# Two-layer graph attention on one Trainium2 core: five statements moved in the instruction streams of SyncE, VectorE and ScalarE

## The chip, the core and the metric

The kernel runs on one core of one Trainium2 chip. The metric is the device time of the whole program in microseconds (us). Each engine of the core runs its own list of instructions in the order in which it was written: TensorE (PE in the profile, with its weight loads as PEld), VectorE (DVE), ScalarE (ACT), GpSimd (POOL) and SyncE (SP, which here issues every DMA). The engines meet only at semaphores: an instruction that waits holds up everything behind it on its own engine.

## The reference

Input `x` is 128 graphs of 64 nodes with 768 features, and `adj` holds the edges. Two layers follow each other. Cut to what is computed:

```
h = relu(layernorm(x))
x = x + L0(h, adj)
h = relu(layernorm(x))
x = x + L1(h, adj)

L0: q, k, v = h@Wq + bq, h@Wk + bk, h@Wv + bv          # 6 heads of 128
    probs = softmax(q k^T / sqrt(128) + (adj ? 0 : -9e15))
    ctx @ Wf + bf,   ctx = probs v

L1: h_a = feat @ W_a ; th = tanh(h_a)                  # 12 heads of 64
    attn = leaky(th.w_src + (th.w_dst)^T), masked by adj, softmax
    out  = elu(attn h_a + b)
    gate = sigmoid(feat @ H_w^T + H_b)
    gate * out + (1 - gate) * feat
```

All values are float32. The kernel reaches that precision with float16 matrix products: each operand is split into a high and a low float16 part, and three products (high-high, high-low, low-high) are summed.

## The kernel before, in words

**Tiling.** Four graphs are worked on at a time, as two tiles (t = 0, 1) of 128 rows, two graphs each. There are 32 such groups. Everything of a group stays on the core between its load and its store.

**Rounds.** The function `steps` calls `one(i, now, mid, last, nxt)` on every engine. In round i, group i goes through layer 0 (`now`), group j = i - 1 through the first part of layer 1 (`mid`), and group p = i - 2 through its end (`last`), while the rows of group i + 1 are normalised (`nxt`). Rounds 0, 1, 2 are written out, rounds 3 to 30 are a loop, rounds 31 to 33 are written out again. `second` is round 1. Because three groups are in flight, the order of the statements in `one` is the schedule of each engine.

**One round on TensorE.** Q columns of group i in two halves (L779, into `pair_att`; the first half is interleaved with leftover pieces of the previous output product, L1033), attention of group p for tile 0 (`attend`, L795), K columns half 0, attention for tile 1, K columns half 1 (L779), V of tile 0, scores (L878), V of tile 1, the projection `project_h` of group j for both tiles and its gate for tile 0 (all L753), the context of group i (L894), the gate of tile 1 with the small products `logit_operands` (L919, L923) in it, the `logits` (L940), and seven products of the output projection (`form_product`, L1033).

**The parts that the change touches.**
- SyncE: `first_probabilities` (L603) turns the probabilities of tile 0 of group j by DMA transposes, at the end of each round. In round 1 the stores of four quarters of the weight `WF`, high and low part (`store_form`, L617), stand ahead of it.
- VectorE, rounds with `mid`: `biased_columns(1, ...)` (L1261) adds the bias to the second half of Q and frees `pair_att1`, on which `attend(1)` of TensorE waits (semaphore `q_ready`). `low_part(1, ...)` (L1257), twice, forms the low part of group j's normalised rows, and waits for ScalarE's `normalise` (L1885, semaphore `full_made1`).
- VectorE, rounds with `last`: `output_min(1, p)` (L1311) takes min(o, 0) of tile 1 of group p for the ELU, and waits for `o_biased`, which GpSimd's `add_bias(1)` (L2294) gives. `output_last(1, p)` (L1318, L1321, L1329, L1332) ends the group. `variance(0, rows, i + 1)` (L1217, L1227, L1230) makes the moments of the next rows; GpSimd's `power` (L2268) makes the reciprocal root from them.
- ScalarE, rounds 2 to 30: `h_parts(0)` is `h_tanh(0)` (L1988) and `h_high(0)` (L1995) of group j, tile 0; L2170 writes the high part of layer 0's probabilities, and waits for `p0_ready`, the end of VectorE's `normal0` (L1416). VectorE's `p0_low` (L1431) waits for L2170. GpSimd's `products(t)` (L2327, L2328) multiplies the tanh by two rows of weights; between `products(0)` and `products(1)` stands `add_output_bias(0)` (L2370). VectorE's `h_source(t)` (L1436) sums a product of tile t, and from tile 1 a chain of VectorE steps runs to `spread_over_heads(1)` (the second L1543), on which `logits` of tile 1 on TensorE waits.

## Time and profile before

| what | value |
|---|---|
| median of three runs | 2481.13 us (2480.71 to 2481.67) |
| profiled execution, its own time | 2481.67 us |
| span of its trace | 2479.9 us |
| granted TensorE clock, mean | 0.996 of full speed |
| instructions | 56765 |
| VectorE busy | 2057.5 us (83%) |
| ScalarE busy | 993.1 us (40%) |
| GpSimd busy | 751.3 us (30%) |
| chain of work that ended last | PE 90%, DVE 5%, SPq 2% |

The span is the time between the first and the last instruction in the trace; the profiled execution's own time is 1.8 us longer. Every busy share is over the whole span. The chain of work that ended last is followed backwards from the last instruction, at each step to what released it. In the rows below, a timeline row's bracket at the end gives the idle time of that engine just before it and what ended it.

### The profile page before, as it was taken

How to read it: one execution, taken by the hardware profiler on the slowest of the kernel's cores; microseconds unless marked ns; L12 is line 12 of the kernel's file. 1: busy time of each engine (PE TensorE's matmuls, PEld its weight loads, DVE VectorE, ACT ScalarE, POOL GpSimd, SP SyncE). 2: the span in 40 equal slices, each digit the busy share in tenths (PEclk: the TensorE clock that was granted, in tenths of full speed). 3: DMA queues.
4: the chain of work that ended last, by engine and by line, in shares of the span. 5: the costliest groups of instructions: out<-in, count | busy, mean ns of one | idle time of the engine just before them, and what ended most of it. 6: DMA issues, size and time to landing. Idle time of an engine off the chain costs nothing.

```text
span 2479.9 us, 56765 instructions
## 1 busy us (share of the span) xinstructions
PE 2433.5 (98%) x22691; PEld 1737.5 (70%) x22691; DVE 2057.5 (83%) x3100; ACT 993.1 (40%) x1295; POOL 751.3 (30%) x531
## 2 busy tenths in 40 slices
PE   7899999999999999999999999999999999999997
PEld 6666777766777767777667777667777667777665
DVE  7877888888888888888888888888888888888878
ACT  6433433434333434333434333343334343434334
POOL 0223323323313233323233223333233233132331
PEclk9999999999999999999999999999999999999999
DMA  7365655555656555655555555555555556565542
GB/s 262 91 146 151 144 149 137 124 151 147 148 142 146 119 150 140 154 143 137 126 150 139 155 138 129 141 153 143 147 139 124 150 148 148 143 145 118 149 119 52
DMA packets 607737, 349.47 MB, mean 141 GB/s; under 512 B 516304, under 2 KB 533200, under 8 KB 607696
## 3 DMA queue, kind: packets, MB, share of 16 engines
q1 hardware_dynamic: 607696, 348.88, 55.9%
q8 instruction: 31, 0.51, 0.1%
q14 instruction: 10, 0.08, 0.0%
HBM read 172.60 MB, written 29.88 MB: 82 GB/s over the span
## 4 chain that ended last, share of the span: by engine, by line
PE 90%; DVE 5%; SPq 2%; issue 1%; ACT 1%; DMA 1%; POOL 0%; DVEq 0%; POOLq 0%
PE pair_prj L753 42%; PE pair_prj L779 14%; PE pair_att L779 14%; PE pair_prj L1033 12%; PE pair_att L795 3%; PE pair_att L878 2%; PE pair_att L894 1%; PE pair_att L940 1%; SPq L596 1%; DVE w_lo L1211 1%; PE pair_prj L767 1%; SPq L590 1%; DMA arena<-arena 1%; DVE arena L1257 0%; DMA arena<-in_x 0%
## 5 line engine op out<-in xcount | busy, mean ns | idle before, releaser
L753 PE MATMUL pair_prj<-w_hi,arena 128*128 128x512 f16 (+1 forms) x4776 | 1119.8, 325 | 7.7 <-DVE arena L1452 3.8
L753 PE MATMUL pair_prj<-w_lo,arena 128*128 128x512 f16 (+1 forms) x2388 | 776.1, 325 | 0.0
L753 PEld LDWEIGHTS pair_prj<-w_hi,arena 128*128 128x128 f16 x4776 | 467.2, 98 | 312.9 <-DVE arena L1452 4.1
L779 PE MATMUL pair_prj<-arena,w_hi 128*128 128x256 f16 x2376 | 395.8, 274 | 4.8 <-issue 4.1
L779 PE MATMUL pair_att<-arena,w_hi 128*128 128x256 f16 x2160 | 360.0, 273 | 0.0
L753 PEld LDWEIGHTS pair_prj<-w_lo,arena 128*128 128x128 f16 x2388 | 233.8, 98 | 147.6
L779 PE MATMUL pair_prj<-arena,w_lo 128*128 128x256 f16 x1188 | 325.4, 274 | 0.0
L2268 POOL TENSOR_TENSOR rstd<-var_eps,minus_half 128x2 f32<-128x2 f32 x62 | 73.6, 1187 | 790.1 <-DVE var_eps L1230 780.4
L779 PE MATMUL pair_att<-arena,w_lo 128*128 128x256 f16 x1080 | 294.4, 273 | 0.0
L779 PEld LDWEIGHTS pair_prj<-arena,w_hi 128*128 128x128 f16 x2376 | 229.3, 98 | 32.3 <-issue 4.7
L1033 PE MATMUL pair_prj<-w_hi,arena 128*128 128x384 f16 x870 | 250.2, 326 | 0.0
L2327 POOL TENSOR_TENSOR arena<-arena,src_row 128x768 f32<-128x768 f32 x62 | 122.7, 1980 | 397.4 <-ACT arena L1988 392.4
L1885 ACT ACTIVATE h_hi<-arena,shift,rstd 128x768 f16<-128x768 f32 x124 | 120.6, 1019 | 299.5 <-DVE shift L1235 299.5
L779 PEld LDWEIGHTS pair_att<-arena,w_hi 128*128 128x128 f16 x2160 | 211.4, 98 | 36.8
L1910 ACT ACTIVATE p_place<-p_place 128x768 f32<-128x768 f32 x62 | 52.4, 845 | 342.5 <-DVE p_place L1585 342.5
L1257 DVE TENSOR_TENSOR arena<-arena,h_hi 128x768 f16<-128x768 f32 x124 | 118.5, 986 | 66.2 <-ACT arena L1885 66.2
L2294 POOL TENSOR_TENSOR arena<-arena,b_row 128x768 f32<-128x768 f32 x60 | 108.6, 1810 | 196.8 <-DVE arena L1298 196.8
L2299 POOL TENSOR_TENSOR arena<-arena 128x768 f32<-128x768 f32 x60 | 108.8, 1813 | 172.9 <-ACT arena L1926 172.9
L1931 ACT ACTIVATE arena<-arena 128x768 f32<-128x768 f32 x60 | 50.6, 843 | 253.2 <-DVE arena L1311 253.2
L1496 DVE SCALAR_TENSOR_TENSOR arena<-pair_prj,w_undo,arena 128x384 f32<-128x384 f32 x203 | 124.3, 612 | 28.4 <-PE pair_prj L1033 28.4
L2328 POOL TENSOR_TENSOR arena<-arena,dst_row 128x768 f32<-128x768 f32 x62 | 132.8, 2142 | 0.0
L1885 ACT ACTIVATE arena<-arena,shift,rstd 128x768 f32<-128x768 f32 x128 | 123.8, 1013 | 9.9 <-DVE shift L1653 5.0
(243 smaller groups left out, 4017.0 us busy)
## 6 DMA issues: line engine op xcount, KB each, us to landing
w_hi<-forms SPq DMA_DIRECT2D x179, 288.0 KB, 4.3
w_lo<-forms SPq DMA_DIRECT2D x179, 288.0 KB, 4.9
arena<-in_x SPq DMA_DIRECT2D x63, 768.0 KB, 4.3
out<-arena SPq DMA_DIRECT2D x64, 384.0 KB, 2.3
arena<-arena SPq DMA_DIRECT2D x31, 768.0 KB, 3.6
arena<-arena SPq DMA_TRANSPOSE x372, 3.4
arena<-in_L_gnn_Wq SPq DMA_DIRECT2D x2, 1152.0 KB, 9.0
arena<-in_L_gnn_Wk SPq DMA_DIRECT2D x2, 1152.0 KB, 11.1
```

The source lines that it names most:

```text
L753: mm = nc.tensor.matmul(pair[:, lo:hi], lhs(a, k), weight(m, k, b)[:, lo:hi], start=(k == 0 and n == 0), stop=(k == KT - 1 and n == 2))
L779: mm = nc.tensor.matmul(pair[:, c * 256:(c + 1) * 256], weight(m, k, a)[:, o:o + P], (ht0_hi, ht0_lo)[b][:, k, :], start=(k == 0 and n == ...
L795: mm = nc.tensor.matmul(pair_att[t][:, c], pt[:, a, :], hv[:, t, c], start=(n == 0), stop=(n == 2))
L1033: mm = nc.tensor.matmul(place, terms[a][:, k, :], w, start=(opens and k == 0 and q == 0), stop=(k == 2 and q == 2), skip_group_check=not o ...
L1257: nc.vector.tensor_tensor(h_lo[:, t, :], rows[:, t, :], h_hi[:, t, :], ALU.subtract)\
L1496: nc.vector.scalar_tensor_tensor(x1[:, t, columns(half)], place, col(w_undo, WF), x1[:, t, columns(half)], ALU.mult, ALU.add).then_inc(x1_ ...
L1885: return nc.scalar.activation(dst[:, t, :], src[:, t, :], ACT.Relu, bias=shift[n][:, t:t + 1], scale=rstd[n][:, t:t + 1])
L2268: nc.gpsimd.tensor_tensor(rstd[n][:], var_eps[n][:], minus_half[:], ALU.pow).then_inc(rstd_ready[n], 1)
L2294: nc.gpsimd.tensor_tensor(o, o, b1_row[:].unsqueeze(1).broadcast_to([P, H1, E1]), ALU.add)\
L2299: nc.gpsimd.tensor_tensor(held(g)[:, t, :], held(g)[:, t, :], scratch(t, g)[2], ALU.add)\
L2327: nc.gpsimd.tensor_tensor(by_src, th, src_row[:], ALU.mult).then_inc(src_prod, 1)
L2328: nc.gpsimd.tensor_tensor(by_dst, th, dst_row[:], ALU.mult).then_inc(dst_prod, 1)
```

## The change

Five statements are moved; none is added or taken away, and no engine has more or fewer instructions. In the diff, `mid`, `last`, `nxt` and `second` are as above.

```diff
@@ SyncE
                 if seven(i):
                     late_forms()
+                if mid:
+                    first_probabilities(j, j + 1)
                 if second:
                     sp.wait_ge(forms_stored, TERMS_STORED)
                     for form, (kh, nh) in ((B11, (0, 0)), (B12, (0, 1)), (B21, (1, 0)), (B22, (1, 1))):
                         for part in range(2):
                             store_form(form, part, quarter_of((w_hi, w_lo)[part][:, WF], kh, nh))
-                if mid:
-                    first_probabilities(j, j + 1)
@@ VectorE
                 if carried:
                     offset(1, j)
+                if mid:
+                    low_part(1, 0, 2 * j + 1)
+                    low_part(1, 1, 2 * j + 2)
                 if now:
                     dve.wait_ge(q_psum, 2 * i + 2)
                     biased_columns(1, q_pair(i, 1), qt, bq_col, col(w_undo, WQ), q_ready)
-                if mid:
-                    low_part(1, 0, 2 * j + 1)
-                    low_part(1, 1, 2 * j + 2)
@@ VectorE
+                if last:
+                    output_min(1, p)
                 second = isinstance(i, int) and i == 1
                 if nxt and not second:
                     dve.wait_ge(rows_loaded, DMA * (i + 2))
                     variance(0, rows, i + 1)
                 if last:
-                    output_min(1, p)
                     output_last(1, p)
@@ ScalarE, in layer 0's part of a round
                         zero_gaps()
                     else:
                         high_values(1)
-                    if early:
-                        h_parts(0)
                     act.wait_ge(p0_ready, i + 1)
                     nc.scalar.activation(blocks(e0[0]), p0, ACT.Copy, scale=P_TOP).then_inc(p0_hi_made, 1)
@@ ScalarE, in layer 1's part of a round
                 if mid:
-                    if second or not nxt:
-                        h_parts(0)
+                    h_parts(0)
                     if second:
                         normalise_next()
                     h_parts(1)
```

On SyncE only round 1 changes, since only there do the stores stand between. On ScalarE rounds 2 to 30 change.

VectorE in the loop of rounds 3 to 30, between the second half of Q and layer 1's output of tile 0. `L1257` is `low_part(1, ...)`, `L1261` on `pair_att` is the second half of Q, `L1298` the first step of the output of tile 0:

```order
-L1723 REGISTER_ALU
-L1261 SCALAR_TENSOR_TENSOR arena<-pair_att,w_undo,bq_col 128x768 [waits q_psum]
 L1256 ISA
 L1257 TENSOR_TENSOR arena<-arena,h_hi 128x768 [waits full_made1]
 L1256 REGISTER_ALU
 L1257 TENSOR_TENSOR arena<-arena,h_hi 128x768 [waits full_made1]
+L1726 REGISTER_ALU
+L1261 SCALAR_TENSOR_TENSOR arena<-pair_att,w_undo,bq_col 128x768 [waits q_psum]
 L1296 REGISTER_ALU
 L1298 TENSOR_TENSOR arena<-pair_att,rinv 128x768 [waits o_psum,rinv1_scaled]
```

The second half of Q now stands behind both low parts, and so behind the wait for ScalarE's normalised rows.

VectorE, later in the same loop round. `L1298` is the first step of the output of tile 1, `L1261` on `pair_prj` the second half of K, `L1311` is `output_min(1, p)`, `L1217` to `L1230` the variance of the next rows, `L1318` the first step of `output_last(1, p)`:

```order
 L1298 TENSOR_TENSOR arena<-pair_att,rinv 128x768 [waits o_psum,rinv1_scaled]
 L1261 SCALAR_TENSOR_TENSOR arena<-pair_prj,w_undo,bk_col 128x768 [waits k_psum]
-L1754 ISA
+L1311 TENSOR_SCALAR arena<-arena 128x768 [waits o_biased]
+L1756 ISA
 L1217 BN_STATS bn_out<-arena 128x6 [waits rows_loaded]
 L1217 BN_STATS bn_out<-arena 128x6 x3
```

The minimum now stands ahead of the variance, one instruction behind the second half of K.

ScalarE in round 2, the kernel before (rows 118 to 124 of its list; the loop has the same sequence). `L2170` is the high part of layer 0's probabilities, `L1988` and `L1995` are tanh and high part of group j, tile 0 and then tile 1:

```order
118 L1981 ISA
119 L1988 ACTIVATE arena<-pair_prj,w_undo 128x768 [waits diff_ready,h_psum]
120 L1995 ACTIVATE arena<-pair_prj 128x768
121 L2170 ACTIVATE arena<-p_place 128x12x64 [waits p0_ready]
122 L1981 REGISTER_ALU
123 L1988 ACTIVATE arena<-pair_prj,w_undo 128x768 [waits dst_prod,h_psum]
124 L1995 ACTIVATE arena<-pair_prj 128x768
```

The same place in the changed kernel (its line numbers are one higher here, and one lower for the high part of the probabilities):

```order
118 L2169 ACTIVATE arena<-p_place 128x12x64 [waits p0_ready]
119 L1982 ISA
120 L1989 ACTIVATE arena<-pair_prj,w_undo 128x768 [waits diff_ready,h_psum]
121 L1996 ACTIVATE arena<-pair_prj 128x768
122 L1982 REGISTER_ALU
123 L1989 ACTIVATE arena<-pair_prj,w_undo 128x768 [waits dst_prod,h_psum]
124 L1996 ACTIVATE arena<-pair_prj 128x768
```

The tanh of tile 0 now stands behind an instruction that waits for `p0_ready`.

## Rows read from the trace of the kernel before

**Rows 1.** The page, part 1: TensorE's busy time, share, instructions.
```profile
PE 2433.5 (98%) x22691; PEld 1737.5 (70%) x22691; DVE 2057.5 (83%) x3100; ACT 993.1 (40%) x1295; POOL 751.3 (30%) x531
```
**Rows 2.** Timeline of ScalarE (start us, us, engine, line, operation), rounds 4 and 30.
```profile
367.25 0.90 ACT L1988 ACTIVATE arena<-pair_prj,w_undo 128x768 f32<-128x768 f32 x1 [1.07 <-PE pair_prj L753]
...
2318.88 0.90 ACT L1988 ACTIVATE arena<-pair_prj,w_undo 128x768 f32<-128x768 f32 x1 [1.12 <-PE pair_prj L753]
```
**Rows 3.** Timeline of VectorE and TensorE at the logits of round 15.
```profile
1210.48 1.81 DVE L1543 TENSOR_TENSOR arena<-pair_prj,of_head 128x768 bf16<-128x768 f32 x2
1212.52 0.50 PE L940 MATMUL pair_att<-arena,logit_lhs 128*128 128x512 bf16 x2 [0.19 <-DVE arena L1543]
```
**Rows 4.** Timelines of ScalarE, VectorE, GpSimd, round 16, around layer 0's probabilities.
```profile
1268.18 0.90 ACT L1988 ACTIVATE arena<-pair_prj,w_undo 128x768 f32<-128x768 f32 x1 [1.11 <-PE pair_prj L753]
1269.73 0.84 ACT L2170 ACTIVATE arena<-p_place 128x768 f16<-128x768 f32 x1
...
1268.73 0.96 DVE L1416 TENSOR_TENSOR p_place<-p_place,rinv 128x768 f32<-128x768 f32 x1
1270.60 1.58 DVE L1431 SCALAR_TENSOR_TENSOR arena<-p_place,arena 128x768 f16<-128x768 f32 x1 [0.91 <-ACT arena L2170]
1277.41 0.95 DVE L1436 TENSOR_REDUCE src_dst<-arena 128x12 f32<-128x768 f32 x1 [2.58 <-POOL arena L2327]
...
1269.16 2.20 POOL L2327 TENSOR_TENSOR arena<-arena,src_row 128x768 f32<-128x768 f32 x1 [12.87 <-ACT arena L1988]
1271.32 2.52 POOL L2328 TENSOR_TENSOR arena<-arena,dst_row 128x768 f32<-128x768 f32 x1
1275.58 1.79 POOL L2327 TENSOR_TENSOR arena<-arena,src_row 128x768 f32<-128x768 f32 x1
```
**Rows 5.** Timelines of GpSimd and VectorE, round 16, around the minimum of tile 1.
```profile
1251.36 1.81 POOL L2294 TENSOR_TENSOR arena<-arena,b_row 128x768 f32<-128x768 f32 x1 [6.39 <-DVE arena L1298]
1253.12 1.81 POOL L2299 TENSOR_TENSOR arena<-arena 128x768 f32<-128x768 f32 x1
1255.04 0.94 POOL L2268 TENSOR_TENSOR rstd<-var_eps,minus_half 128x2 f32<-128x2 f32 x1
...
1252.12 1.93 DVE L1217 BATCH_NORM_STATS2 bn_out<-arena 128x6 f32<-128x384 f32 x4
1254.46 0.49 DVE L1230 TENSOR_SCALAR var_eps<-mean_var 128x2 f32<-128x2 f32 x1
1254.87 0.55 DVE L1311 TENSOR_SCALAR arena<-arena 128x768 f32<-128x768 f32 x1
1256.33 0.96 DVE L1318 SCALAR_TENSOR_TENSOR arena<-arena 128x768 f32<-128x768 f32 x1 [0.91 <-ACT arena L1931]
```
**Rows 6.** Timelines of VectorE and GpSimd: a cast beside GpSimd, a power alone.
```profile
1205.11 0.73 DVE L1530 CAST parts_place<-src_dst 128x48 bf16<-128x48 f32 x1
...
1203.98 1.81 POOL L2370 TENSOR_TENSOR arena<-arena,bf_row 128x768 f32<-128x768 f32 x1
...
137.56 0.69 POOL L2268 TENSOR_TENSOR rstd<-var_eps,minus_half 128x2 f32<-128x2 f32 x1 [14.76 <-DVE var_eps L1230]
```
**Rows 7.** Timelines of ScalarE, VectorE, TensorE, round 16, around Q's second half.
```profile
1238.46 1.93 ACT L1885 ACTIVATE arena<-arena,shift,rstd 128x768 f32<-128x768 f32 x2
...
1236.40 1.01 DVE L1261 SCALAR_TENSOR_TENSOR arena<-pair_att,w_undo,bq_col 128x768 f32<-128x768 f32 x1
1239.50 1.88 DVE L1257 TENSOR_TENSOR arena<-arena,h_hi 128x768 f16<-128x768 f32 x2 [2.09 <-ACT arena L1885]
...
1241.83 1.21 PE L795 MATMUL pair_att<-arena,p_place 128*128 128x64 f16 x36
```
**Rows 8.** SyncE's stores in round 1, its transposes behind, TensorE's `attend(1)` of round 2.
```profile
L617 SPq DMA_DIRECT2D forms<-w_hi x4: 595/760/895, 149.7 to 154.3; - x4
...
171.95 9.41 SPq L596 DMA_TRANSPOSE p_place<-arena  x4
...
189.41 0.78 PE L795 MATMUL pair_att<-arena,p_place 128*128 128x64 f16 x21
```

## The prediction

> **What bounds the kernel now.** I read the page's engine shares first: TensorE is busy 98% of the span [rows 1], so this is a kernel with almost no slack on TensorE, and an edit on another engine can win little but can lose much: the whole idle time of TensorE is 2479.9 - 2433.5 = 46.4 us. Then I looked in ScalarE's timeline for one instruction that comes once a round, the tanh of tile 0. From round 4 to round 30 it moves from 367.25 to 2318.88, which is 1951.63 us for 26 rounds, 75.06 us each [rows 2]. That is the clock of the kernel; 28 of the 32 groups' rounds (3 to 30) run in it, so a microsecond a round is worth 28 us.
>
> Next, the waits of TensorE inside a round. In the steady rounds there is one that counts: the logits of tile 1 start at 1212.52, behind 0.19 us of idle, released by `spread_over_heads(1)` on VectorE, which ended at 1210.48 + 1.81 = 1212.29 [rows 3]. So the round is set by a loop of two legs. Leg one is TensorE: logits, output products, Q, K, V, `project_h(0)`, 55.7 us without a pause, until it releases the tanh of tile 0 at 1268.18 (ScalarE had been idle 1.11 us for it). Leg two is tanh, then GpSimd's four operations from 1269.16 to 1277.37, then VectorE from `h_source(1)` at 1277.41 [rows 4] to the next `spread_over_heads(1)`. In leg two nobody has slack: what is added there is added to the round.
>
> There is a second loop, which is not closed in the kernel before but nearly: VectorE itself. From the end of the spread, 1212.29, its list runs to the end of `normal0` (`p0_ready`) at 1268.73 + 0.96 = 1269.69 [rows 4], that is 57.40 us, with few pauses. Before, nothing of leg two waited for `p0_ready`: the tanh started 1.51 us ahead of it.
>
> **The move on ScalarE** ties the two together. Now the tanh stands behind L2170, which starts at 1269.73 and takes 0.84 us [rows 4]. It does not start earlier than before, because `p0_ready` comes at 1269.69 and the two h instructions had just ended: nothing is won for the probabilities. Successive ScalarE instructions overlap by about 0.09 us, so the tanh starts at 1269.73 + 0.75 + 0.05 (a register step that was hidden in the idle time) = 1270.53 instead of 1268.18, and ends 0.90 later at 1271.43. Something is given back: GpSimd's first two operations took 2.20 and 2.52 us, the third of the same form 1.79 [rows 4]. The long ones lie beside L1416 and `p0_low` of VectorE, and `p0_low` itself took 1.58 us. If GpSimd starts at 1271.51, `p0_low` (about 1270.6 to 1271.55) is over, and each of the four takes 1.77 to 1.81: the last one ends at 1271.51 + 3 x 1.77 + 1.80 = 1278.62, and `h_source(1)` starts at 1278.65, not 1277.41. Price: 1.24 us a round, if `p0_ready` stays where it is. Bounds: 0.9, if a further GpSimd step shrinks, to 2.35, if GpSimd gets no faster.
>
> **The move of the minimum** shifts `p0_ready`, since all of VectorE's list between it and `normal0` is without slack (the same 57.40 us). The minimum waits for GpSimd's L2294, which ends at 1251.36 + 1.81 = 1253.17; VectorE reaches it at about 1252.1, so one microsecond of wait. That would be nearly free, because the old order had 0.91 us of idle ahead of L1318 (waiting for the exponential that follows the minimum) and that idle goes. But at 1253.12, ahead of the minimum's earliest start of 1253.20, GpSimd starts L2299, until 1254.93 [rows 5]. What do VectorE operations of this kind do beside a GpSimd operation? L1230, of the same operation and type on two columns, started at 1254.46 and ended at 1254.95, with GpSimd's L2299 at 1254.93 [rows 5]; the cast L1530 started at 1205.11 and ended at 1205.84, with L2370 on GpSimd ending at 1205.79 [rows 6]. Tiny operations, held until GpSimd was through. In the other direction `power` took 0.94 us when it started under L1311 [rows 5] and 0.69 alone [rows 6]. So I expect the minimum to be held until about 1254.93 - 0.13, and the variance to start 0.48 later. With the 0.1 us from the Q move (below) that is 1255.38. From the variance's start to L1318 it is then 2.34 to L1230 (1254.46 - 1252.12) and 0.08 more, since GpSimd is quiet: L1318 at 1257.80 instead of 1256.33, 1.47 us late. Lower bound 0.1, if the minimum runs at once.
>
> Then `power` for the next rows becomes ready at about 1257.97, in the middle of L1318 (1257.80 to 1258.76). The operations L1318 to L1332 read two tensors each; the nearest rows for such a pair are L1416 and `p0_low` beside L2327 and L2328, with 0.4 and 0.7 us of hold-up [rows 4]. If `power` waits for L1318 and then L1321 for `power`, VectorE loses about 0.4 us, and two 0.19 us operations of GpSimd behind it may cost 0.15: 0.55 in all, between 0 and 0.9.
>
> The Trainium skill's page "SBUF — State Buffer", section "Who interferes with whom", bears on this last price, which no row here shows directly: a VectorE instruction with two SBUF inputs and a GpSimd instruction that reads SBUF exclude each other, and the one that starts first keeps the port for its whole length. By that rule the 0.55 is paid in each round; without it 28 x 0.55 = 15 us of the sum would go.
>
> **The move of the low parts** puts the second half of Q behind them. They wait for ScalarE until 1239.50 and take 1.88 us, and Q's second half (1.01 us) ran in that gap from 1236.40 [rows 7]. Now it starts at 1241.30 and ends at about 1242.3. Waiting for it is `attend(1)`, which TensorE reached at 1241.83 [rows 7]: a stall of about 0.5 us a round. Alone that would lengthen leg one, 0.5 x 29 = 15 us. Beside the growth of VectorE's loop it costs nothing, since TensorE then has more than that to wait anyway; only round 31, which has neither of the other moves, pays 0.5. Behind the late Q half, the output of tile 0 slips by 0.95, but GpSimd was busy with L2299 in that time, so 0.1 is left. The low parts are no earlier (their wait is ScalarE's), so their transposes win nothing.
>
> **The move on SyncE** happens once. Eight stores of about 0.76 us of issue, 6.1 us, now stand behind the first transposes and ahead of those at 171.95, which until 181.36 mostly waited; `attend(1)` needs them at 189.41 [rows 8]. They slip by 2 to 3 us and still land. I take 0, between 0 and 5 us once.
>
> **Sum.** A round grows by 1.24 + 1.47 + 0.55 = 3.26 us: each term shifts the start of leg two's end against the last spread, and the next round starts from there. 28 x 3.26 = 91.3, plus 0.5 for round 31; round 2 has slack of its own and counts 0, within 1. Against the profiled execution's own 2481.67 us that is 2573; that execution lies 0.5 above the median 2481.13, so 2572 for a median. The line's own range goes from 28 x 2.6 (no clash with `power`, GpSimd a little faster) = 73, 2554, to 28 x 3.8 = 106, 2588.
>
> **Rivals.**
> - *The minimum is not held.* Then 0.1 stays of its term and the round grows by 1.24 + 0.1: 28 x 1.34 = 37.5, 2519. Against it speaks L1230 in rows 5; for it, that no 768-wide minimum is seen beside GpSimd.
> - *Only TensorE's own new stall counts*, because the tanh's lateness is absorbed between GpSimd and the logits: 15 us, 2496. Against it: GpSimd to VectorE is back to back, 1277.37 to 1277.41 [rows 4].
> - *Faster.* If the minimum's early exponential and the quiet variance pulled `p0_ready` more than 1.3 us ahead, the tanh would again wait for TensorE alone, GpSimd's 0.4 + 0.7 us of hold-up would go, and the 0.19 us pause at the logits with it: 28 x 0.19 = 5.3 us, 2476. It decides from `p0_ready` at 1268.4; the most the idle of 0.91 us can give is not enough.
> - *The moves do nothing measurable*: 2481. It would need slack in leg two that the rows deny.
> - *Worse*: more collisions of VectorE and GpSimd than counted, over 2588.
>
> **Chances.** Forecast 0.70, minimum not held 0.12, TensorE's stall alone 0.05, faster 0.03, no change 0.02, worse 0.08. What a measurement of this kernel can tell from no change is about 0.2%, 5 us; so faster 0.03, same 0.03, slower 0.94. The range runs from 2512 (the second case with its spread) to 2588.
>
> **What would show it.** The tanh of tile 0 should be about 78.3 us apart from round to round, and start right behind the high part of the probabilities; its wait for TensorE (1.1 us in [rows 2, 4]) should be gone. The minimum of tile 1 should last about 1.7 us where it lasted 0.55, and L2327 and L2328 of tile 0 drop to 1.8. `attend(1)` should show a wait for Q's second half of about 0.5. TensorE's pauses should add up to about 3.3 us a round, mostly at L753 behind `low_values`, at L919 and at L940. I am wrong if the minimum takes 0.55, or if the tanh keeps its 75 us.

## The result and the profile after

The changed kernel takes 2551.71 us (median of 4 runs, 2551.19 to 2554.45), the kernel before on the same chip 2481.4 (4 runs, 2480.71 to 2482.12). The ratio is 1.0286, with a 95% interval from 1.0268 to 1.0303: slower by 70 us, where 91 were forecast. The time lies inside the range and 20 us below the predicted 2572.

From the page of the changed kernel, part 1 (busy us, share of the span, instructions) and the costliest group of VectorE in part 5 (busy us, mean ns of one; then the idle time ahead of them and what ended it):

```profile
PE 2456.2 (96%) x22691; PEld 1730.1 (68%) x22691; DVE 2082.1 (82%) x3100; ACT 990.9 (39%) x1295; POOL 742.3 (29%) x531
...
L1311 DVE TENSOR_SCALAR arena<-arena 128x768 f32<-128x768 f32 x60 | 81.0, 1349 | 86.5 <-POOL arena L2292 86.5
```

The same group in the trace of the kernel before, by lines and forms:

```profile
L1311 DVE TENSOR_SCALAR arena<-arena 128x768 f32<-128x768 f32 x60 | 34.8, 580 | 82.8 <-POOL arena L2294 82.8
```

TensorE fell from 98% [rows 1] to 96%. Its busy time rose too, by 22.7 us for the same instructions. The ends of matmuls are modelled in this profile, and what the rise consists of is not known, so I count the cost by the round and not by this share. The group of L1311 shows where the change is felt first: 60 minimums (two tiles of 30 groups) took 580 ns in the mean and now take 1349, which is 46 us more. In the round shown below tile 0's, at 1276.58, still took 0.56, and tile 1's took 2.14. Nothing calls this a wait. The record of a VectorE instruction that is held by GpSimd simply grows.

The clock of the kernel, the tanh of tile 0 in rounds 4 and 30, from ScalarE's timeline of the changed kernel (line 1989, which was 1988; start us, us):

```profile
372.28 0.88 ACT L1989 ACTIVATE arena<-pair_prj,w_undo 128x768 f32<-128x768 f32 x1
...
2389.72 0.88 ACT L1989 ACTIVATE arena<-pair_prj,w_undo 128x768 f32<-128x768 f32 x1
```

2017.44 us for 26 rounds are 77.59 us each, against 75.06 in [rows 2]: 2.53 more, and 28 x 2.53 = 70.8 us, the whole loss. The bracket with the wait for TensorE is gone, as it should be when the tanh no longer hangs on TensorE.

The timelines of VectorE, GpSimd, ScalarE and TensorE in round 16 of the changed kernel (GpSimd's lines stand 2 lower than before). They answer to [rows 4, 5, 7]:

```profile
1241.96 1.81 DVE L1543 TENSOR_TENSOR arena<-pair_prj,of_head 128x768 bf16<-128x768 f32 x2
...
1284.78 2.14 DVE L1311 TENSOR_SCALAR arena<-arena 128x768 f32<-128x768 f32 x1 [1.00 <-POOL arena L2292]
1286.84 1.93 DVE L1217 BATCH_NORM_STATS2 bn_out<-arena 128x6 f32<-128x384 f32 x4
1289.26 0.95 DVE L1318 SCALAR_TENSOR_TENSOR arena<-arena 128x768 f32<-128x768 f32 x1
1290.25 0.96 DVE L1321 TENSOR_TENSOR arena<-arena 128x768 f32<-128x768 f32 x1
...
1301.68 0.96 DVE L1416 TENSOR_TENSOR p_place<-p_place,rinv 128x768 f32<-128x768 f32 x1
1303.55 0.96 DVE L1431 SCALAR_TENSOR_TENSOR arena<-p_place,arena 128x768 f16<-128x768 f32 x1 [0.91 <-ACT arena L2169]
1311.53 0.95 DVE L1436 TENSOR_REDUCE src_dst<-arena 128x12 f32<-128x768 f32 x1 [2.58 <-POOL arena L2325]
...
1282.94 1.81 POOL L2292 TENSOR_TENSOR arena<-arena,b_row 128x768 f32<-128x768 f32 x1 [6.39 <-DVE arena L1298]
1284.70 1.80 POOL L2297 TENSOR_TENSOR arena<-arena 128x768 f32<-128x768 f32 x1
1289.43 1.34 POOL L2266 TENSOR_TENSOR rstd<-var_eps,minus_half 128x2 f32<-128x2 f32 x1 [2.93 <-DVE var_eps L1230]
1290.75 0.52 POOL L2315 TENSOR_TENSOR keep_rstd<-rstd,to_true 128x2 f32<-128x2 f32 x1
1304.38 1.81 POOL L2325 TENSOR_TENSOR arena<-arena,src_row 128x768 f32<-128x768 f32 x1 [12.97 <-ACT arena L1989]
1306.14 1.81 POOL L2326 TENSOR_TENSOR arena<-arena,dst_row 128x768 f32<-128x768 f32 x1
...
1302.67 0.84 ACT L2169 ACTIVATE arena<-p_place 128x768 f16<-128x768 f32 x1 [2.66 <-DVE p_place L1416]
1303.42 0.88 ACT L1989 ACTIVATE arena<-pair_prj,w_undo 128x768 f32<-128x768 f32 x1
...
1273.86 1.22 PE L795 MATMUL pair_att<-arena,p_place 128*128 128x64 f16 x36 [0.38 <-DVE arena L1261]
1316.86 0.22 PE L919 MATMUL pair_prj<-node_eye,dst_terms 128*128 128x64 bf16 x2 [1.32 <-DVE arena L1520]
```

Read it from the spread of the round before, whose end is 1241.96 + 1.81 = 1243.77. Every moment below is counted from there (before, from 1212.29), so that the two rounds can be laid over each other:

| moment, us after the spread's end | before | after | later by |
|---|---|---|---|
| L1318 of VectorE starts | 44.04 | 45.49 | 1.45 |
| end of L1416 (`p0_ready`) | 57.40 | 58.87 | 1.47 |
| tanh of tile 0 starts | 55.89 | 59.65 | 3.76 |
| L1436 (`h_source(1)`) starts | 65.12 | 67.76 | 2.64 |
| next spread ends, by the round's length | 75.06 | 77.59 | 2.53 |

The minimum starts when L2292 ends and lasts until 1286.92. GpSimd's L2297 ends at 1286.50; the 0.56 us that a minimum takes alone, laid behind 1286.37, 0.13 ahead of that end, gives this moment. So the list of VectorE is 1.45 us longer. The tanh hangs on the end of that list and so takes the whole shift with it. GpSimd then gives 1.12 back, since its first two products take 1.81 each instead of 2.20 and 2.52 [rows 4]: from tanh to L1436 it is 8.11 now and was 9.23.

### The profile page after: what moved, and what is told of

It is laid out like the page before. It is cut to its first block, busy times and chain, and to the rows that moved or that the text cites. A ratio compares the mean times of both kernels' runs of the same rounds, so it can differ in the third digit from the quotient of the medians.

```text
span 2551.5 us, 56765 instructions
## 1 busy us (share of the span) xinstructions
PE 2456.2 (96%) x22691; PEld 1730.1 (68%) x22691; DVE 2082.1 (82%) x3100; ACT 990.9 (39%) x1295; POOL 742.3 (29%) x531
## 4 chain that ended last, share of the span: by engine, by line
DVE 32%; PE 26%; issue 21%; POOL 13%; ACT 5%; DMA 1%; SPq 0%; DVEq 0%; POOLq 0%; ACTq 0%
PE pair_prj L1033 10%; PE pair_prj L753 8%; PE pair_att L779 5%; DVE bn_out L1217 5%; POOL arena L2292 4%; POOL arena L2325 4%; DVE arena L1329 2%; ACT arena L1886 2%; DVE arena L1321 2%; DVE arena L1318 2%; POOL arena L2297 2%; DVE sum L1282 2%; POOL arena L2326 2%; DVE arena L1261 2%; ACT h_hi L1886 1%
## 5 line engine op out<-in xcount | busy, mean ns | idle before, releaser
L753 PE MATMUL pair_prj<-w_hi,arena 128*128 128x512 f16 (+1 forms) x4776 | 1128.2, 326 | 8.5 <-DVE arena L1446 6.3
L753 PE MATMUL pair_prj<-w_lo,arena 128*128 128x512 f16 (+1 forms) x2388 | 778.2, 326 | 0.0
L753 PEld LDWEIGHTS pair_prj<-w_hi,arena 128*128 128x128 f16 x4776 | 466.8, 98 | 328.6 <-DVE arena L1446 12.5
L2266 POOL TENSOR_TENSOR rstd<-var_eps,minus_half 128x2 f32<-128x2 f32 x62 | 84.8, 1368 | 867.4 <-DVE var_eps L1230 860.0
L753 PEld LDWEIGHTS pair_prj<-w_lo,arena 128*128 128x128 f16 x2388 | 233.7, 98 | 147.9 <-issue 1.0
L2325 POOL TENSOR_TENSOR arena<-arena,src_row 128x768 f32<-128x768 f32 x62 | 112.1, 1807 | 397.9 <-ACT arena L1989 393.0
L1257 DVE TENSOR_TENSOR arena<-arena,h_hi 128x768 f16<-128x768 f32 x124 | 118.6, 987 | 93.7 <-ACT arena L1886 93.7
L2292 POOL TENSOR_TENSOR arena<-arena,b_row 128x768 f32<-128x768 f32 x60 | 108.4, 1807 | 198.0 <-DVE arena L1298 196.4
L2297 POOL TENSOR_TENSOR arena<-arena 128x768 f32<-128x768 f32 x60 | 109.0, 1817 | 173.0 <-ACT arena L1927 173.0
L1311 DVE TENSOR_SCALAR arena<-arena 128x768 f32<-128x768 f32 x60 | 81.0, 1349 | 86.5 <-POOL arena L2292 86.5
```

What stands on the lines that cost most here:

```text
L753: mm = nc.tensor.matmul(pair[:, lo:hi], lhs(a, k), weight(m, k, b)[:, lo:hi], start=(k == 0 and n == 0), stop=(k == KT - 1 and n == 2))
L1257: nc.vector.tensor_tensor(h_lo[:, t, :], rows[:, t, :], h_hi[:, t, :], ALU.subtract)\
L1311: nc.vector.tensor_scalar(s2, s1, 0.0, None, ALU.min).then_inc(o_min, 1)
L2266: nc.gpsimd.tensor_tensor(rstd[n][:], var_eps[n][:], minus_half[:], ALU.pow).then_inc(rstd_ready[n], 1)
L2292: nc.gpsimd.tensor_tensor(o, o, b1_row[:].unsqueeze(1).broadcast_to([P, H1, E1]), ALU.add)\
L2297: nc.gpsimd.tensor_tensor(held(g)[:, t, :], held(g)[:, t, :], scratch(t, g)[2], ALU.add)\
```

## The experiments

All times are medians, each against the kernel before timed beside it on the same chip. "A round" is the mean length of one round in the loop. The first four each do one part of the change to the kernel before.

**tanh_only**: the two h operations of tile 0 behind the high part of the probabilities, nothing else.

```
-                    if early:
-                        h_parts(0)
                     act.wait_ge(p0_ready, i + 1)
...
-                    if second or not nxt:
-                        h_parts(0)
+                    h_parts(0)
```

> The kernel before with the ScalarE move alone (the tanh of tile 0 behind the high part of layer 0's probabilities). Theory, that the tanh now hangs on the end of VectorE's normal0: the round grows by the 2.26 us by which it starts later, less the 1.1 us that GpSimd wins back, less 0.1, so 1.1 us a round, 28 rounds, 31 us: 2512. Rival, that the whole 70 us are the tanh's and the minimum adds nothing: 2551. Rival, that the tanh's lateness is only paid because VectorE is late for another reason: 2481.

Measured: 2509.17 against 2481.82, ratio 1.0114 (1.0097 to 1.013), a round of 76.11, 1.05 longer. The term of 1.24 stands within 0.2. Some 0.1 of it is absorbed at L1461 of VectorE, as the table behind the last experiment shows.

**min_only**: the minimum of tile 1 ahead of the variance, nothing else.

```
+                if last:
+                    output_min(1, p)
                 second = isinstance(i, int) and i == 1
                 if nxt and not second:
                     dve.wait_ge(rows_loaded, DMA * (i + 2))
                     variance(0, rows, i + 1)
                 if last:
-                    output_min(1, p)
                     output_last(1, p)
```

> The kernel before with the minimum of tile 1 moved ahead of the variance, alone. Theory: it is held by GpSimd's add and makes the end of normal0 1.35 us late, but before the ScalarE move nothing on TensorE's path waits for that end within 1.5 us, so the time stays: 2481, at most 5 more. Rival, that the hold costs on its own wherever it stands: 28 x 1.35 = 38 us more, 2519.

Measured: 2554.75 against 2481.82, ratio 1.0295 (1.0277 to 1.0312), a round of 77.7. The theory and the rival both fell. The smallest of the moves alone costs as much as the whole change. Where it goes is seen in the timelines of VectorE, ScalarE and GpSimd in a round of this kernel:

```profile
1286.44 2.15 DVE L1311 TENSOR_SCALAR arena<-arena 128x768 f32<-128x768 f32 x1 [0.99 <-POOL arena L2295]
1303.34 2.27 DVE L1416 TENSOR_TENSOR p_place<-p_place,rinv 128x768 f32<-128x768 f32 x1
1306.52 1.57 DVE L1431 SCALAR_TENSOR_TENSOR arena<-p_place,arena 128x768 f16<-128x768 f32 x1 [0.91 <-ACT arena L2171]
1319.52 0.56 DVE L1461 TENSOR_TENSOR arena<-pair_att,arena 128x384 f32<-128x384 f32 x1 [0.75 <-DMA arena<-arena]
...
1302.00 0.90 ACT L1989 ACTIVATE arena<-pair_prj,w_undo 128x768 f32<-128x768 f32 x1 [0.34 <-PE pair_prj L753]
1305.64 0.84 ACT L2171 ACTIVATE arena<-p_place 128x768 f16<-128x768 f32 x1 [2.03 <-DVE p_place L1416]
...
1302.98 1.81 POOL L2328 TENSOR_TENSOR arena<-arena,src_row 128x768 f32<-128x768 f32 x1 [9.91 <-ACT arena L1989]
1304.75 2.53 POOL L2329 TENSOR_TENSOR arena<-arena,dst_row 128x768 f32<-128x768 f32 x1
1307.23 2.52 POOL L2371 TENSOR_TENSOR arena<-arena,bf_row 128x768 f32<-128x768 f32 x1
1310.82 1.81 POOL L2328 TENSOR_TENSOR arena<-arena,src_row 128x768 f32<-128x768 f32 x1 [1.06 <-DVE src_dst L1441]
```

The minimum is held (2.15). Its delay brings L1416 behind the start of GpSimd's first product, 1303.34 against 1302.98; in the kernel before L1416 was ahead, 1268.73 against 1269.16 [rows 4]. So it is held as well, 2.27 us instead of 0.96. `p0_ready` is then 1.35 + 1.31 = 2.66 late. My theory had counted only the first of these.

It had also taken for granted that nothing on TensorE's path waits for `p0_ready` within 1.5 us. Something does. L1461, the first of VectorE's `whole_sums`, waits for the DMA transposes of the next rows (semaphore `ht_landed`), in the row above for 0.75 us. SyncE issues these (L590) behind the transposes of layer 0's probabilities (L596), and those wait for the high part that ScalarE makes behind `p0_ready`. The timelines of SyncE in the kernel before and in min_only:

```profile
1270.67 5.75 SPq L596 DMA_TRANSPOSE arena<-arena  x4
1276.75 2.58 SPq L590 DMA_TRANSPOSE arena<-h_hi  x2
...
1306.58 5.77 SPq L596 DMA_TRANSPOSE arena<-arena  x4
1312.69 2.54 SPq L590 DMA_TRANSPOSE arena<-h_hi  x2
```

In both, the first of them is issued 0.97 or 0.98 us behind the end of L1416. VectorE's L1461 in the kernel before, in the changed kernel and in min_only, by lines and forms (the last field is the idle time ahead of it, with its cause):

```profile
L1461 DVE TENSOR_TENSOR arena<-pair_att,arena 128x384 f32<-128x384 f32 x29 | 16.1, 557 | 3.1 <-DMA arena<-arena 2.5
L1461 DVE TENSOR_TENSOR arena<-pair_att,arena 128x384 f32<-128x384 f32 x29 | 15.9, 549 | 0.0
L1461 DVE TENSOR_TENSOR arena<-pair_att,arena 128x384 f32<-128x384 f32 x29 | 16.1, 557 | 20.1 <-DMA arena<-arena 20.1
```

So the kernel before already had a loop from `p0_ready` through ScalarE, SyncE and the transposes to L1461 and the spread, with no slack. A delay of `p0_ready` is paid in full, 28 x 2.63 = 74 us here. GpSimd also waits 1.06 for VectorE's L1441, a wait that the kernel before did not have, but the DMA wait at L1461 ends later than what follows from that.

**low_only**: the low parts ahead of Q's second half.

```
+                if mid:
+                    low_part(1, 0, 2 * j + 1)
+                    low_part(1, 1, 2 * j + 2)
                 if now:
                     dve.wait_ge(q_psum, 2 * i + 2)
                     biased_columns(1, q_pair(i, 1), qt, bq_col, col(w_undo, WQ), q_ready)
-                if mid:
-                    low_part(1, 0, 2 * j + 1)
-                    low_part(1, 1, 2 * j + 2)
```

> The kernel before with the low parts moved ahead of the second half of Q, alone. Theory: TensorE stalls 0.54 us at attend(1) in 29 rounds and nothing takes it back: 16 us more, 2497. Rival, that the pause at the logits (0.3 us a round) takes part of it back because VectorE gets further ahead: about 7 us more, 2488.

Measured: 2495.21 against 2481.82, ratio 1.0055 (1.0038 to 1.0071), 13.4 us more, between the theory and its rival and nearer to the theory. The wait is where it was expected, in the waits of TensorE's weight loads in this kernel (us in total, times, longest us):

```profile
PEld pair_att L795 <- DVE arena L1261: 18.1, 28, 0.7
```

TensorE's stall makes the tanh late, and in its old place the tanh stands ahead of the high part of the probabilities: the transposes are issued 1.4 us behind the end of L1416 instead of 1.0, and L1461 waits for them (10.9 us in 29 times).

**stores_only**: SyncE's first transposes of round 1 ahead of the eight stores.

```
+                if mid:
+                    first_probabilities(j, j + 1)
                 if second:
                     sp.wait_ge(forms_stored, TERMS_STORED)
...
-                if mid:
-                    first_probabilities(j, j + 1)
```

> The kernel before with the eight weight stores of round 1 issued behind the transposes of tile 0, alone. Theory: once, and covered: 2481, within 2. Rival, that the transposes behind them land late for attend(1) of round 2: up to 5 us more.

Measured: 2481.46 against 2481.82, ratio 1.0 (0.999 to 1.001). The timelines of SyncE and TensorE in this kernel:

```profile
178.60 6.58 SPq L596 DMA_TRANSPOSE p_place<-arena  x4
...
189.18 1.21 PE L795 MATMUL pair_att<-arena,p_place 128*128 128x64 f16 x36
```

The transposes end their issue at 185.18, 3.8 us later than before [rows 8] (I had said 2 to 3), and TensorE still starts `attend(1)` without a pause.

Alone, the four moves cost 27.4, 72.9, 13.4 and nothing, 114 us in sum; together they cost 70. So the next two kernels take one move out of the changed kernel.

**all_but_min**: the changed kernel with the minimum back behind the variance.

```
-                if last:
-                    output_min(1, p)
                 second = isinstance(i, int) and i == 1
...
                 if last:
+                    output_min(1, p)
                     output_last(1, p)
```

> The changed kernel with the minimum back behind the variance (tanh, low parts and stores stay moved). Theory: the tanh's loop bounds the round, 1.1 us over before, and the 0.54 us that TensorE loses at attend(1) lie in its slack: 2509 to 2513. Rival, that the two add up, 27 and 14 us: 2523.

Measured: 2514.84 against 2480.56, ratio 1.0132 (1.0115 to 1.0149), a round of 76.22. It is 2 us above the theory's span and 8 below the rival's time. The minimum's move is worth 36 to 37 us in the changed kernel, half of the loss. The low parts and the stores add 6 to 7 us to tanh_only (each kernel against its own kernel before, and by the bare times), not the 13.4 of low_only: TensorE waits at L919 anyway, as counted in the prediction. Half of what is left, 0.1 us a round, is `p0_ready` that much later; the rest does not show in the loop.

**all_but_tanh**: the changed kernel with the tanh back ahead of the probabilities.

```
+                    if early:
+                        h_parts(0)
                     act.wait_ge(p0_ready, i + 1)
...
-                    h_parts(0)
+                    if second or not nxt:
+                        h_parts(0)
```

> The changed kernel with the tanh of tile 0 back ahead of the high part of the probabilities. If the minimum alone makes the time, and the tanh's move in the changed kernel costs nothing because the probabilities are late anyway: 2553 to 2558, as with the minimum alone. Rival, that the tanh's move has its own share of the 70 us: 2525.

Measured: 2558.99 against 2480.56, ratio 1.0316 (1.0299 to 1.0333). The move that costs 27 us alone saves 7 to 8 beside the minimum's, which neither the theory nor its rival had. The timelines of VectorE and GpSimd in this kernel:

```profile
1305.24 2.27 DVE L1416 TENSOR_TENSOR p_place<-p_place,rinv 128x768 f32<-128x768 f32 x1
1308.42 1.58 DVE L1431 SCALAR_TENSOR_TENSOR arena<-p_place,arena 128x768 f16<-128x768 f32 x1 [0.91 <-ACT arena L2171]
...
1304.89 1.81 POOL L2328 TENSOR_TENSOR arena<-arena,src_row 128x768 f32<-128x768 f32 x1 [9.91 <-ACT arena L1989]
1306.65 2.53 POOL L2329 TENSOR_TENSOR arena<-arena,dst_row 128x768 f32<-128x768 f32 x1
```

The same picture as in min_only: L1416 behind the first product, 2.27 long. With the tanh behind `p0_ready`, GpSimd cannot start before L1416 is done, and it keeps its 0.96. That brings `p0_ready` 1.3 us forward, and most of it is paid back, since the way from `p0_ready` to the spread is 1.1 us longer with the moved tanh.

**small_add**: is it really GpSimd's second add that holds the minimum? This is the changed kernel, with the add of tile 1 over 2 of its 768 columns.

```
 def add_h(t, g):
     pool.wait_ge(h_again, 2 * g + t + 1)
-    nc.gpsimd.tensor_tensor(held(g)[:, t, :], held(g)[:, t, :], scratch(t, g)[2], ALU.add)\
-        .then_inc(h_added, 1)
+    width = 2 if t == 1 and not is_end(g) else C
+    nc.gpsimd.tensor_tensor(held(g)[:, t, 0:width], held(g)[:, t, 0:width],
+                            scratch(t, g)[2][:, 0:width], ALU.add).then_inc(h_added, 1)
```

> The changed kernel, with GpSimd's add of the normalised rows of tile 1 (L2297) cut to 2 of 768 columns in rounds 2 to 31, so most of that sum is left out. Theory, that the minimum is only held because that add has the port: the minimum falls from 2.14 to about 0.56 us, normal0 ends at its old place, and the round is that of the tanh move alone: 2509 to 2514. Rival, that the minimum's early place costs by its wait for the bias: the minimum stays long or the time stays above 2530.

Measured: 2505.72 against 2480.56, ratio 1.0099 (1.0082 to 1.0116), a round of 76.01. The timelines of VectorE and GpSimd in this kernel:

```profile
1264.15 0.56 DVE L1311 TENSOR_SCALAR arena<-arena 128x768 f32<-128x768 f32 x1 [0.99 <-POOL arena L2292]
...
1264.07 0.20 POOL L2298 TENSOR_TENSOR arena<-arena 128x2 f32<-128x2 f32 x1
```

Same wait ahead of it (0.99), same place in the order, and 0.56 instead of 2.14. The round gives back 1.58 us, and the kernel 45 to 46, where the move costs 36 to 37. Some 6 of the remaining 9 us are seen in VectorE's list: with neither the minimum nor L1230 held (0.17 us here, 0.50 in all_but_min), L1318 starts 0.23 us earlier in the round than in all_but_min, 43.91 us after the spread's end against 44.14. The last 3 stay open. The time is 3 us under the theory's span.

**min_small_add**: the same small add with the minimum's move alone, to see whether the dear cascade of min_only hangs on that one hold.

```
+                if last:
+                    output_min(1, p)
...
+    width = 2 if t == 1 and not is_end(g) else C
...
```

> The kernel before with the minimum moved alone (which took 2555), and with GpSimd's add of tile 1 cut to 2 of 768 columns in rounds 2 to 31, so most of that sum is left out. Theory, that the whole 73 us start with the minimum being held by that add: the minimum takes 0.56 us, normal0's last step (L1416) ends ahead of GpSimd's first product again and takes 0.96 us instead of 2.27, and the time is that of the kernel before, 2478 to 2483. Rival, that the new place of the minimum is itself late because of its wait for the bias: above 2500.

Measured: 2477.38 against 2481.08, ratio 0.9983 (0.9974 to 0.9992), ten runs. The timeline of VectorE in this kernel:

```profile
1250.03 0.56 DVE L1311 TENSOR_SCALAR arena<-arena 128x768 f32<-128x768 f32 x1 [0.99 <-POOL arena L2295]
...
1265.35 0.96 DVE L1416 TENSOR_TENSOR p_place<-p_place,rinv 128x768 f32<-128x768 f32 x1
```

77 us gone against min_only, and L1416 is back to 0.96. Both steps of the cascade start at the held minimum. The kernel is also 4 us faster than the one before, a little under the theory's span.

The last three look for a version that beats both kernels. [rows 4] shows GpSimd's bias of tile 0 between the two products; it can stand behind them.

**bias_behind**: on the kernel before.

```
                     products(0)
-                    if early:
-                        add_output_bias(0)
                     products(1)
+                    if early:
+                        add_output_bias(0)
+                    target_terms()
                     if early:
                         add_output_bias(1)
-                    target_terms()
```

> The kernel before, with GpSimd's first add_output_bias of a round moved from between products(0) and products(1) to behind products(1), and the second to behind target_terms. Theory: the round is set by tanh, four GpSimd operations, then VectorE; the second products start when their tanh is ready, 0.6 us earlier, which is more than the pause of about 0.33 us that TensorE has at the logits: 28 x 0.33 = 9 us less, 2472. Rival, that another VectorE step or the moved adds take the place of that wait: 2481.

Measured: 2481.01 against 2480.56, ratio 1.0003 (0.9993 to 1.0013), ten runs. The gain of 9 us did not come; the rival that named another VectorE step was right. The timelines of VectorE and GpSimd in this kernel:

```profile
1280.52 0.56 DVE L1461 TENSOR_TENSOR arena<-pair_att,arena 128x384 f32<-128x384 f32 x1 [0.59 <-DMA arena<-arena]
...
1271.98 1.81 POOL L2327 TENSOR_TENSOR arena<-arena,src_row 128x768 f32<-128x768 f32 x1 [1.16 <-ACT arena L1988]
```

`h_source(1)` came earlier by 0.6 us, and VectorE now waits 0.59 at L1461 for the transposes of the next rows. That is the whole gain: L1461 starts as far behind `p0_ready` as before.

**turn_ahead**: on the kernel before, SyncE turns the high part of the next rows ahead of the probabilities in rounds 2 to 30.

```
+                ahead = nxt and not first and not second
+                if ahead:
+                    after_held(sp, transposes_held, v_psum, 2 * i + 2)
+                    transpose_rows(0, 0, ht0_hi, i + 1)
                 if now and not first:
                     after_held(sp, transposes_held, p0_gaps, i)
...
                 if nxt:
-                    after_held(sp, transposes_held, v_psum, 2 * i + 2)
-                    transpose_rows(0, 0, ht0_hi, i + 1)
+                    if not ahead:
+                        after_held(sp, transposes_held, v_psum, 2 * i + 2)
+                        transpose_rows(0, 0, ht0_hi, i + 1)
```

> The kernel before with one thing moved on SyncE in rounds 2 to 31 where there is a next group: the DMA transposes of the high part of the next rows are issued ahead of those of layer 0's probabilities, in time in which SyncE waits. Theory: the rows' transposes land about 2 us earlier, but the wait that bounds the round is GpSimd's, so only round 2 wins, about 1 us: 2480, within 3. Rival, that the landing bounds every round: 2472.

Measured: 2476.98 against 2481.08, ratio 0.9984 (0.9975 to 0.9993), eleven runs, some 4 us faster. The theory had 1 us, once: it held that the landing bounds no round. L1461 has no wait left here and starts 0.1 us earlier in the mean round, so the landing did bound the rounds, by that much; behind it stands the wait for GpSimd. The waits of TensorE's weight loads at the logits in this kernel (19.4 us in 38 times in the kernel before):

```profile
PEld pair_att L945 <- issue: 12.7, 29, 1.1
```

**both_ahead**: bias_behind and turn_ahead together.

```
                     products(0)
+                    products(1)
...
+                if ahead:
+                    after_held(sp, transposes_held, v_psum, 2 * i + 2)
+                    transpose_rows(0, 0, ht0_hi, i + 1)
```

> The same with GpSimd's two bias adds behind the products as well, which alone gave 2481 because VectorE's first whole sum then waited 0.59 us a round for those transposes to land. Theory: both waits gone, the pause of 0.3 us at the logits goes in every round: 28 x 0.3 = 8 to 10 us less, 2471 to 2473. Rival, a third wait behind them: 2481.

Measured: 2471.99 (2469.98 to 2472.42) against 2481.08, ratio 0.9963 (0.995 to 0.9977): 9 us faster than before and 80 faster than the changed kernel. The timeline of VectorE in this kernel (lines 5 higher):

```profile
1275.45 0.55 DVE L1466 TENSOR_TENSOR arena<-pair_att,arena 128x384 f32<-128x384 f32 x1
```

And the waits of TensorE's weight loads at the logits:

```profile
PEld pair_att L945 <- issue: 1.1, 1, 1.1
```

The DMA wait of bias_behind is gone, and with it the pause of TensorE at the logits. Alone the two were worth 0 and 4 us, together 9.

**One table for all of them.** Means over the 25 or 26 rounds that lie whole between 320 and 2360 us of each trace, in us. The first column counts from the end of the spread, the second from the first, the third from there to the end of the next spread:

| kernel | `p0_ready` | to the start of L1461 | to the spread's end | round |
|---|---|---|---|---|
| before | 57.40 | 13.86 | 3.81 | 75.06 |
| low_only | 57.49 | 14.21 | 3.81 | 75.51 |
| min_only | 60.07 | 13.81 | 3.81 | 77.69 |
| all_but_tanh | 60.18 | 13.83 | 3.81 | 77.82 |
| tanh_only | 57.40 | 14.92 | 3.79 | 76.11 |
| all_but_min | 57.50 | 14.92 | 3.80 | 76.22 |
| small_add | 57.29 | 14.92 | 3.80 | 76.01 |
| after | 58.87 | 14.92 | 3.80 | 77.59 |
| bias_behind | 57.41 | 13.81 | 3.81 | 75.02 |
| both_ahead | 57.77 | 13.18 | 3.80 | 74.75 |

With the tanh in its old place L1461 waits for the transposes, 13.8 us behind `p0_ready` (the upper rows and bias_behind). With the tanh moved, the way through tanh, GpSimd and `h_source(1)` takes 14.92 and has become the longer one, and the DMA wait is gone. So the tanh's move costs 14.92 - 13.86 = 1.06 us a round, and the minimum's move costs what it does to `p0_ready`: 1.37 us beside the moved tanh, 2.67 without, where L1416 is held too. In 28 rounds these come to 30, 75 and 71 us, where 27, 73 and 70 were measured.

## Why the prediction was right, and where it was not

- **The loop.** That a microsecond in leg two or, through the moved tanh, in VectorE's list is a microsecond of the round held for the changed kernel: the shifts in the table of moments add up to the 2.53 us of the round, and 28 times that is the loss. What the prediction had wrong is that the second loop was "not closed in the kernel before". It saw that the tanh did not wait for `p0_ready`, and overlooked that SyncE's transposes do, and VectorE's L1461 behind them: that loop was closed, and the longer one by 0.1 us. For the forecast this is worth 3 us; for the minimum's move alone it is the whole price.
- **The tanh, 1.24.** It starts 0.78 after `p0_ready` (0.84 was forecast: the register step of 0.05 does not show), and L1436 8.11 after that, as forecast (8.12). The term measures 2.29 - 1.12 = 1.17 up to `h_source(1)`; the round grows by 1.05 alone, since 0.1 goes into the wait for the transposes that the kernel before had at L1461.
- **The minimum, 1.47.** Held as argued, by GpSimd's add; L1318 1.45 late, `p0_ready` 1.47. The small add shows the holder. The 1.7 us that I named for its length were a slip: my own moments (a start at 1253.20, an end at about 1255.3) give 2.1, and the record is 2.14. The rival in which it is not held fell, and with it the one in which only TensorE's stall counts.
- **The clash with `power`, 0.55: the step that failed.** Half of the mechanism was there. `power` started under L1318 and took 1.34 us (0.69 alone), so it was held. But L1321, which should then have waited for `power`, started at 1290.25, with `power` running until 1290.77, and took 0.96: not held, and nor was any of the 60 L1321 of this shape, both tiles together, in the trace (957 to 959 ns). GpSimd's next operation, L2315, of two columns as well, started at 1290.75, took 0.52 instead of the usual 0.19 and ended 0.06 behind L1321: it was L1321 that held it. From L1318 to `p0_ready` nothing was lost (0.02 us). 28 x 0.55 = 15 of the 20 us of excess lie in this term. The Trainium skill's page "SBUF — State Buffer", section "Who interferes with whom", has the one that starts first keep the port for its whole length; by that rule L1321 should have been held here, and this trace does not agree. It does agree for the minimum and the add of full size, and for L1416 in min_only. The low end of the forecast's own range, 2554, was worked out without this clash, and it is nearer to the time than the forecast.
- **The rest of the excess.** 0.07 x 28 = 2 us is the tanh term. VectorE's leg from `h_source(1)` to the spread's end is 9.83 us against 9.94, 3 us in all: the 3.1 us of idle at L1461 in the kernel before, which the changed kernel does not have.
- **The low parts.** A stall of 0.5 at `attend(1)`, 15 us alone: 0.54 by the gaps in TensorE's issue, and 13.4 alone. In the changed kernel it is hidden in the loop, as forecast: `p0_ready` to L1461 takes 14.92 us with the low parts moved or not. The 0.1 that was booked for the output of tile 0 is there too, 57.50 against 57.40 for `p0_ready`.
- **The stores**: nothing, as said, though the transposes slipped further than I had worked out.
- **TensorE's pauses.** I named 3.3 us a round at L753, L919 and L940. By the gaps in its issue they are 1.49 at L919, 0.36 at the logits, 0.24 at L753, and 0.54 at `attend(1)`: 2.6 in all. The 0.36 was there before as well: from the first product of the logits to the second 0.68 us pass in both kernels (1211.84 to 1212.52, and 1243.33 to 1244.01).
- **What the sum hid.** The terms were added as if each had its price by itself. min_only shows otherwise: 73 us, where my theory for it gave nothing and its rival 38. The moved tanh, booked as a cost, also keeps GpSimd's products away from L1416, and makes the way through tanh and GpSimd longer than the one through the transposes. The prediction followed the order of the changed kernel, where neither comes up, so its total did not need them. That it stayed close without having seen either is in part luck.

What remains open: why L1321 ran freely beside `power`. That L1321 held GpSimd's next operation fits a `power` whose reading of two columns was over before L1321 began, while its record ran on. No run here separates that from an effect of the operation itself, and the profile's spans on GpSimd are rough.

## What to carry to other kernels

Price a moved VectorE instruction by what GpSimd runs at its new time, and then walk down VectorE's list and look for the next instruction that this delay pushes behind a GpSimd start; the second collision can cost as much as the first. In a kernel at 98% TensorE, look for second loops that are closed or nearly so, through DMA issues too: ask of every semaphore that a moved instruction delays who waits for it, on all engines, and not only on the path that binds now. A wait of 3 us in all, at L1461, was the sign of a path that cost 74. Costs of moves do not add, in either direction, so take each one out of the changed kernel as well as putting it alone into the old one; and where a gain fails to come, look at what waits next, which may be the other half of it.

## What the runs showed of the hardware

- A held VectorE operation has no wait in the trace: its record is long. The minimum, 0.55 us free, reads 2.14; L1416, 0.96 free, reads 2.27. The total of VectorE's busy time therefore does not measure its work. The mean of a group, 580 against 1349 ns, does show it.
- Which of the two engines is held goes by who was first: 0.36 us of order between L1416 and L2328 decides whether VectorE takes 2.27 instead of 0.96. VectorE's L1217 was not held: it took 1.93 us beside GpSimd's adds [rows 5] and 1.93 with GpSimd idle (at 1286.84 in the changed kernel). Nor was the reduction L1436, 0.95 us at 1311.53, though GpSimd's L2326 ran from 1311.45 to 1313.27; the reduction L1412 took 0.95 with GpSimd idle.
- A GpSimd `power` over two columns was itself held by VectorE (1.34 instead of 0.69 us), but did not hold L1321, which started 0.52 us ahead of its end.
